# Attention scores in 64-row tiles and 1024-column units, inner-layer weights kept multiplied with the input maps, one side bank in a fused transformer kernel

### What does this kernel compute?

```python
def _recon(params, z):
    W1, b1, W2, b2 = params
    h = jax.nn.gelu(z @ W1.T + b1, approximate=False)
    return z + h @ W2.T + b2
def step(params, x):
    z = x @ t_k.T
    y = x @ t_v.T
    grads = jax.grad(loss_fn)(params, z, y)      # loss: mean((_recon(params, z) - y) ** 2)
    new_params = jax.tree_util.tree_map(lambda p, g: p - LR * g, params, grads)
    return new_params, _recon(new_params, x @ t_q.T)
# attention: q, k, v of the normed rows, rope on q and k, then
logits = einsum('bhqd,bhkd->bhqk', q, k) / sqrt(DH)      # DH = 64
logits = where((j > i) | (i - j > 128), -inf, logits)
attn = exp(logits - logaddexp(logsumexp(logits), attn_sink))
y = einsum('bhqk,bhkd->bhqd', attn, v)
x = x + (y @ proj_w + proj_b)
# then rmsnorm, gate, top 4 of 32 experts, sum of the weighted expert outputs
```

### Which lines change?

- **Scores.** Each head's keys lie in its own 64 rows (`kT`, no zeros). The two heads of a pair are multiplied as two products of 64 rows, in rows 0 to 63 and 64 to 127, into two PSUM banks. A unit is 1024 columns (two banks) instead of 512, there are 6 in an iteration instead of 12, and two such tiles instead of three single banks. Maxima are taken once for 1024 columns; exponentials, normalising, turning and values go by halves of 512 columns, 12 in an iteration. Each of these halves of the first 128 queries is normalised by one tensor_tensor instead of four tensor_scalars, and its values are two products of 256 columns instead of four of 128.
- **Inner layer.** `fast` holds W1 multiplied with the key map and with the query map, so z is not computed: the pre-activation comes from the normed input in one product. The weight gradient is formed against the input (`pull`) and multiplied by two fixed 128x128 matrices (`mats`). The bias is kept as a row in all partitions and its gradient is a product with ones. W2 W2 and dkv W2 are formed in each iteration, so the hidden gradient comes from the input and h without the residual's transpose.
- **Side bank.** Both side chains share one PSUM bank, `side`; the stages are put into other slots, and each waits for the reader of the stage before it. `hT` has two buffers.

The diff, cut to its core (most of the removed lines are left out, since the kernel before is shown above):

```diff
...
 def unit(u):
 
-
-    j, kind = u // 3, u % 3
+    g2, kind = u // 3, u % 3
     if kind < 2:
-        p = 2 * j + kind
-        return [p], True, slice(2 * p, 2 * p + 2)
-    return [2 * j, 2 * j + 1], False, slice(4 * j, 4 * j + 4)
+        return g2, [4 * g2 + 2 * kind, 4 * g2 + 2 * kind + 1], True
+    return g2, [4 * g2 + k for k in range(4)], False
+
+
+def half(v):
+
+    g2, pairs, second = unit(v // 2)
+    n = len(pairs) // 2
+    return g2, pairs[(v % 2) * n:(v % 2 + 1) * n], second
...
-        score = [ps(f"score{i}") for i in range(3)]
+        score = [ps(f"score{i}", 2) for i in range(2)]
         turned = [ps(f"turned{i}") for i in range(2)]
-        side_q, side_f, side_g = ps("side_q"), ps("side_f"), ps("side_g")
+        side_q, side = ps("side_q"), ps("side")
...
-            def scores(n, par, u):
-                A, ap, u, done = at_unit(n, par, u)
+            def scores(n, u):
+                A, ap, u, done = at_unit(n, u)
                 if not live(A):
                     return
-                pairs, second, _ = unit(u)
-                g2 = pairs[0] // 4
-                dst = score[u % 3]
+                g2, pairs, second = unit(u)
+                dst, b = score[u % 2], len(pairs)
                 if u == 0:
                     pe.wait_ge(s["qk_out"], A * CHUNKS + 4)
-                if u == 6 or (u == 2 and A == 0):
+                if u == 3:
                     pe.wait_ge(s["qk_out"], A * CHUNKS + CHUNKS)
-                after(pe, s["exped"], done - 3)
-                if second:
-                    mm(dst[:], m["ident_bf"][:], m["mask2"][:], start=True, stop=False)
-                    mm(dst[:], qT[:, ap, pairs[0], P:TOK], kpad[:, ap, g2, :, :], start=False, stop=True) \
-                        .then_inc(s["s_ps"], 1)
-                else:
-                    mm(dst[:], m["ident_bf"][:], m["mask1"][:], start=True, stop=False)
-                    for k, p in enumerate(pairs):
-                        ins = mm(dst[:, k * 2 * P:(k + 1) * 2 * P], qT[:, ap, p, 0:P], kpad[:, ap, g2, :, 0:P],
-                                 start=False, stop=(k == 1))
-                    ins.then_inc(s["s_ps"], 1)
...
+            def values(n, v):
+                A, ap, v, done = at_half(n, v)
                 if not live(A):
                     return
...
+                g2, pairs, second = half(v)
+                dst, pT = turned[v % 2], probT[:, v % 2, :]
                 pe.wait_ge(s["probT"], done)
...
+                if second:
+                    for k in range(2):
+                        for hh in range(2):
+                            g = 2 * g2 + hh
+                            ins = mm(dst[hh * DH:(hh + 1) * DH, 0:P], vv[:, ap, k, g * DH:(g + 1) * DH],
+                                     pT[:, (2 * hh + k) * P:(2 * hh + k + 1) * P], start=(k == 0), stop=(k == 1))
+                            if k == 1:
+                                ins.then_inc(s["y_ps"], 1)
+                else:
                     for hh in range(2):
                         g = 2 * g2 + hh
...
+                        mm(dst[hh * DH:(hh + 1) * DH, 0:2 * P], vv[:, ap, 0, g * DH:(g + 1) * DH],
+                           pT[:, hh * 2 * P:(hh + 1) * 2 * P], start=True, stop=True).then_inc(s["y_ps"], 1)
...
             def a_products(n, par):
                 F, O = n, n - 1
                 if not (live(F) or live(O)):
                     return
...
                 if live(F):
...
+                    pe.wait_ge(s["xT"], F + 1)
+                else:
+                    pe.wait_ge(s["place"], n - 4)
+                after(pe, s["w"], 2 * n)
+                if n == 0:
+                    pe.wait_ge(s["mats"], 2)
+                for t in range(TPS):
+                    tok = slice(t * P, (t + 1) * P)
+                    if live(F):
+                        ins = mm(side[:, t * HID:(t + 1) * HID], xnT[:, par, tok], fast[:, 0:HID], start=True, stop=True)
+                    if live(O):
+                        ins = mm(side[:, (TPS + t) * HID:(TPS + t + 1) * HID], xnT[:, 1 - par, tok],
+                                 fast[:, HID:2 * HID], start=True, stop=True)
+                if live(F):
+                    mm(side[:, 4 * HID:5 * HID], nat[:, 2 * P:], fast[:, W2], start=True, stop=True)
+                    ins = mm(side[0:HID + 1, 5 * HID:6 * HID], fast[:, W2B], fast[:, W2], start=True, stop=True)
                 ins.then_inc(s["a_ps"], 1)
...
+            def h_turn(n, par):
+                F, O = n, n - 1
+                if not (live(F) or live(O)):
+                    return
+                lo, hi = (0 if live(F) else TPS), (2 * TPS if live(O) else TPS)
+                if live(n - 4):
+                    pe.wait_ge(s["x2"], TPS * (n - 4) + TPS)
+                else:
+                    pe.wait_ge(s["G"], 2 * n + 2)
+                pe.wait_ge(s["gelu"], n + 1)
+                for k in range(lo, hi):
+                    ins = tr(side[0:HID + 1, k * P:(k + 1) * P], h[:, k, :], ident[:])
+                ins.then_inc(s["h_ps"], 1)
+            def residual(n, par):
                 F = n
                 if not live(F):
                     return
...
+                pe.wait_ge(s["G"], 2 * F + 2)
+                pe.wait_ge(s["hT2"], F + 1)
+                for t in range(TPS):
+                    dst, tok = side[:, TOK + t * HID:TOK + (t + 1) * HID], slice(t * P, (t + 1) * P)
+                    mm(dst, xnT[:, par, tok], gx[:], start=True, stop=False)
+                    mm(dst, hT2[:, tok], g2x[:], start=False, stop=True)
+                for t in range(TPS):
+                    tok = slice(t * P, (t + 1) * P)
+                    mm(side[:, tok], xnT[:, par, tok], dkvT[:], start=True, stop=False)
+                    ins = mm(side[:, tok], hT2[:, tok], fast2[:], start=False, stop=True)
+                ins.then_inc(s["r_ps"], 1)
...
             def gradients(n, par):
                 F, O = n, n - 1
                 if not live(F):
                     return
...
                 if live(O):
                     pe.wait_ge(s["x1"], O + 1)
...
+                else:
+                    pe.wait_ge(s["r"], F + 1)
+                    pe.wait_ge(s["da"], F + 1)
+                first, last = dict(start=True, stop=False), dict(start=False, stop=True)
+                mm(side[:, 5 * HID:6 * HID], xn[:, 0, :], da[:, 0, :], **first)
+                mm(side[:, 5 * HID:6 * HID], xn[:, 1, :], da[:, 1, :], **last).then_inc(s["pull_ps"], 1)
+                mm(side[:, W2B], r[:, 0, :], h[:, 0, :], **first)
+                mm(side[:, W2B], r[:, 1, :], h[:, 1, :], **last)
+                mm(side[:, B1], m["ones"][:], da[:, 0, :], **first)
+                mm(side[:, B1], m["ones"][:], da[:, 1, :], **last)
+                mm(side[0:HID + 1, TOK:TOK + P], h[:, 0, :], r[:, 0, :], **first)
+                mm(side[0:HID + 1, TOK:TOK + P], h[:, 1, :], r[:, 1, :], **last).then_inc(s["pull_ps"], 1)
+            def pulled(n, par):
+                F = n
+                if not live(F):
+                    return
+                pe.wait_ge(s["pull"], F + 1)
+                mm(side[:, 0:HID], mats[:, 0:P], pull[:], start=True, stop=True)
+                mm(side[:, HID:2 * HID], mats[:, P:2 * P], pull[:], start=True, stop=True).then_inc(s["g_ps"], 1)
...
+            def project(n, par, t):
+                B = n - 4
+                if not live(B):
+                    return
+                cols = slice(t * P, (t + 1) * P)
+                if t == 0:
+                    pe.wait_ge(s["x2"], TPS * B + 1)
+                elif live(n - 1):
+                    pe.wait_ge(s["a_tok"], n + 1)
+                    if live(n):
+                        pe.wait_ge(s["G"], 2 * n + 2)
+                else:
+                    after(pe, s["place"], B)
+                pe.wait_ge(s["yT"], B * HALVES + HALVES - 2 * t)
+                bias(side[:, cols], QKV, QKV + D)
+                for p in range(PAIRS):
+                    ins = mm(side[:, cols], yT[:, par, p, cols], m["wproj"][:, p, :], start=False,
+                             stop=(p == PAIRS - 1))
+                ins.then_inc(s["proj_ps"], 1)
...
-            side = {0: [x_turn, project(1, 0)], 1: [z_products, project(1, 1)], 2: [a_products, project(0, 0)],
-                    3: [z_rows, project(0, 1)], 5: [residual_cols], 6: [residual_rows, h2_turn],
-                    7: [hidden_grad, gate], 8: [output], 9: [ranks], 10: [gradients], 11: [norm_turn]}
...
+            early = {0: x_turn, 1: a_products, 3: h_turn, 4: residual, 5: output, 6: gradients, 7: pulled, 11: ranks}
+            late = {7: h2_turn, 8: gate, 9: norm_turn}
...
             def iteration(n, par):
...
+                for v in range(HALVES):
+                    if v in early:
+                        early[v](n, par)
+                    values(n, v - 1)
+                    if n == 2 and v == 0:
                         qkv(n, par, 0)
...
```

(189 more changed lines are left out.)

559 lines of the change are left out of this document (216 added, 343 removed).

### What did one profiled run look like?

One profiled execution on the slowest core, in us unless ns is written; L12 is line 12 of the kernel. 1 busy time (PEld: TensorE's weight loads), 2 busy tenths in 40 slices (PEclk: granted clock), 3 DMA queues, 4 the chain that ended last, 5 costly groups with the idle time before them and its releaser, 6 DMA issues. The chain is left out here.

```text
span 1215.3 us, 21473 instructions
## 1 busy us (share of the span) xinstructions
PE 1037.0 (85%) x6263; PEld 701.5 (58%) x6356; DVE 847.3 (70%) x3025; ACT 628.3 (52%) x2211; POOL 484.8 (40%) x644
## 2 busy tenths in 40 slices
PE   4889999999999999999999999999986398777610
PEld 2545666666666666666666666655554288666600
DVE  3448888879797888879798887978884344333307
ACT  1027565656656565666656565675663155444400
POOL 2221214243433334243433424343332357777760
PEclk8689999999999999999999999999999599999955
DMA  5800000000000000000000000000055244443119
GB/s 139 264 20 1 2 1 15 6 20 1 20 1 21 11 11 17 4 20 2 20 6 15 11 10 21 1 21 3 18 203 208 55 116 131 130 123 101 54 52 342
DMA packets 65541, 67.29 MB, mean 55 GB/s; under 512 B 14961, under 2 KB 50706, under 8 KB 65426
## 3 DMA queue, kind: packets, MB, share of 16 engines
q1 hardware_dynamic: 51858, 44.13, 12.3%
q0 software_dynamic: 9216, 19.68, 4.7%
q10 hardware_dynamic: 4352, 2.10, 0.6%
HBM read 30.34 MB, written 35.52 MB: 54 GB/s over the span
## 5 line engine op out<-in xcount | busy, mean ns | idle before, releaser
L1120 POOL TENSOR_TENSOR l_t_cos<-l_t_cos,l_t_sin 128x512 f32<-128x512 f32 (+1 forms) x96 | 104.2, 1086 | 423.9 <-DVE l_t_sin L818 423.8
L985 ACT ACTIVATE l_prob<-l_score,l_nm 128x256 f32<-128x256 f32 (+1 forms) x512 | 213.2, 440 | 1.6 <-DVE l_nm L686 1.5
L996 ACT COPY l_probT<-l_turned 128x512 f32<-128x512 f32 x192 | 112.8, 588 | 144.2 <-PE l_turned L377 143.4
L1314 POOL DMA_INDIRECT expert_out<-e_yo,e_dest x160 | 153.2, 957 | 69.4 <-issue 37.2
L679 DVE TENSOR_REDUCE l_mx<-l_score 128x2 f32<-128x512 f32 (+1 forms) x192 | 131.7, 686 | 67.6 <-PE l_score L361 55.3
L96 POOL DMA_INDIRECT expert_rows<-h,slot x128 | 126.8, 991 | 47.5 <-issue 34.6
L668 DVE TENSOR_SCALAR l_prob<-l_prob,l_rec 128x256 f32<-128x256 f32 (+1 forms) x512 | 136.7, 319 | 6.8
L377 PE MATMUL l_turned<-ident_sb,l_prob 128*128 128x128 f32 x768 | 122.3, 282 | 21.3 <-DVE l_prob L668 19.8
L361 PE MATMUL l_score<-l_kpad,l_qT 128*128 128x512 f32 x256 | 130.7, 592 | 3.1
L393 PE MATMUL l_turned<-l_probT,l_vv 128*64 128x128 f32 x1536 | 126.3, 285 | 2.0 <-ACT l_probT L996 2.0
L393 PEld LDWEIGHTS l_turned<-l_probT,l_vv 128*64 128x64 f32 x1536 | 79.9, 136 | 65.6 <-ACT l_probT L996 35.1
(11 more groups left out here) (237 smaller groups left out, 1963.5 us busy)
## 6 DMA issues: line engine op xcount, KB each, us to landing
expert_rows<-zeros SPq DMA_DIRECT2D x32, 350.0 KB
e_xt<-expert_rows SPq DMA_DIRECT2D x160, 70.0 KB
e_rows<-expert_out SPq DMA_DIRECT2D x16, 512.0 KB, 5.9
wup_sb<-in_wup SPq DMA_DIRECT2D x1, 4096.0 KB, 15.9
expert_out<-e_yo,e_dest POOLq DMA_INDIRECT x160
expert_rows<-zeros SPq DMA_DIRECT2D x32, 70.0 KB, 2.1
expert_rows<-h,slot POOLq DMA_INDIRECT x128, 2.3
out_x<-e_res ACTq DMA_DIRECT2D x16, 128.0 KB, 5.9
```

The costliest lines, as they stand in the source:

```text
L985: ins = A_.activation(prob[:, b, cols], score[u % 3][:, cols], ACT.Exp, bias=nm[:, b, j:j + 1], scale=0.125, accum_out=sums[:, b, j:j + 1])
L996: A_.copy(probT[:, u % 2, :], turned[u % 2][:]).then_inc(s["probT"], 1)
L1120: g.tensor_tensor(t_cos[:, c % 2, 0:w], t_cos[:, c % 2, 0:w], t_sin[:, c % 2, 0:w], ALU.add).then_inc(s["added"], 1)
L1314: g_.indirect_dma_start(m["ys"], bass.IndirectOffsetOnAxis(ap=dest[:, g % FOUND, j:j + 1], axis=0), yo[:, g % YO, j, :], None).then_inc(se ...
```

### How long did it take before?

| | |
|---|---|
| median of 3 runs | 1216.75 us (1215.88 to 1218.48) |
| the profiled execution's own time | 1217.1 us |
| its span in the profile | 1215.3 us |
| PE busy | 1037.0 us, 85% |
| DVE busy | 847.3 us, 70% |
| ACT busy | 628.3 us, 52% |
| POOL busy | 484.8 us, 40% |
| PEld (weight loads, beside PE) | 701.5 us, 58% |

### Did it help?

Slower: a run takes 12.5% more time than it did.

The kernel after takes 1367.27 us (median of 10 runs, 1357.45 to 1375.56), the kernel before beside it 1215.66 us: a ratio of 1.1246, with a 95% interval of 1.1211 to 1.1281. It is 12.5% slower, where 5% faster was forecast.

The account below looks back on a forecast made before the run. TensorE (PE) was taken as the bound: 46 us of work with 3.5 of waits, 49.3 us an iteration, 4 less in about 16.5 iterations: 66 us, with 2 us more for setup. That gave 1152 us, 8 in 10 between 1118 and 1198.

Parts of the forecast that it names:

- two products of 64 rows overlap: Score products: the two 64-row halves of the array overlap as its column halves do, 5.2 us less in an iteration.
- The forecast for no overlap at all: Score products: without any overlap of the two 64-row halves, the kernel's time would be near 1225 us; no separate chance given.
- PE's work falls to 46 us in an iteration: TensorE: work of 51.8 us in a 53.3 us iteration falls to 46 through scores, values and inner chain.
- the remaining stages: PE's work besides scores: values of the first queries give 0.4 us, the shorter inner chain about 0.5.
- DVE's work falls to 41 or 42 us: VectorE: 45 us in an iteration falls to 41 to 42, with fewer maxima, fewer small es operations and copies saved.
- waits come to 3.5 us in an iteration: PE: DVE and the one side bank set a wait in most slots, 3.5 us, where before 1.5 us was lost.
- the clock stays at full speed: PE: the stretch before ran at full clock, and the forecast used its durations, with no term for a slower clock.
- The strongest other way, waits at the shared bank: PE: ten shared-bank handovers cost 0.8 us each, giving 55.5 us an iteration, about 1250 us; slower overall had chance 0.09.

### Why was the prediction wrong?

The forecast was 1152 us; measured were 1367.27 us against 1215.66 us. The main cause is that the score products come too late for the maxima that read them. The changed kernel takes scores in units of 1024 columns, in two tiles, issues a unit at the end of an odd slot and reads its maxima in the next slot. VectorE (DVE) stands idle for them 49.5 us of 240, and then does maxima, rope and side work nearly in one piece while TensorE (PE) waits for it. With one line changed, so that the scores are issued one slot earlier, the kernel took 1238.63 us (a single run): 129 of the 152 us were gone, and the maxima waited 0.0 us.

Step by step:

- **That two products of 64 rows overlap: right.** The forecast was 5.2 us less for scores in an iteration, inferred from the values products, which already share the array by columns. A unit of 1024 columns took 1.07 us from start to start instead of 1.90, 5.0 us less in an iteration. The page TensorEngine Tiling (Array Packing) of the Trainium skill gives up to 2x for such a pair in its section Overview. The trace agrees, with 1.78. With the tiles alone undone the changed kernel took 1421.27 us, 54 us more. So the tiles were a gain even there. The forecast for no overlap at all, near 1225 us, does not come out of its own terms: 5.2 us more in an iteration make 54.7 us with its 3.5 us of waits, 1.4 us more than its 53.3 in about 16.5 iterations, so about 1240 us.
- **That PE's work falls to 46 us in an iteration: off by 2.6 us.** With the clock held up by products that compute nothing, put into PE's waits, its own work was 48.6 us beside 52.7 us before. 0.9 us of the miss is the start of the sum: the forecast counted 54 es operations in 240 us as 4.5 iterations of 53.3 us with 51.8 us of work, while the starts of iterations lie 54.26 us apart. The rest is the saving, 4.1 us instead of about 6. The tiles gave 5.0 us; the remaining stages, for which 0.9 us less was forecast, together cost 0.9 us more. Why is not shown. The rewritten inner chain has fewer steps, but its products of 32 columns take 0.34 us each where two kinds alternate (503.33 to 504.68 us for four), nearly as much as those of 128 columns (0.41 us).
- **That DVE's work falls to 41 or 42 us: right.** It was 41.5 us (42.0 over whole iterations). But the amount of DVE's work did not set the pace; when each piece of it could start did.
- **That waits come to 3.5 us in an iteration: this step failed.** They came to 11.5 us. The forecast named DVE and the one side bank as causes of waits, but put them at a round number over the 1.5 us of before, and did not follow, for the new order, when a score product ends, when the maxima that read it can start, and which stage of PE waits for what DVE does behind them. Before, every slot had the maxima of 512 columns and their es, and the scores came at the start of that slot. After, the scores come at the same place in slots, but every second slot has no maxima and the others have those of 1024 columns, es, rope and mostly a side stage. A sum of busy times can't show that.
- **That the clock stays at full speed: taken for granted, and wrong.** The sum used durations at a granted clock of 1.00. Behind waits of 1.7 to 3.8 us the mean clock of stretches of 4 us fell to 0.50 to 0.82, and it was 0.89 over the 240 us. With filler products in the waits it was 0.99 and the kernel took 1310.38 us (a single run), 57 us less, with idle time and fillers together as long as the idle time had been. So about 4.8 us in an iteration were lost to the slow clock, which is itself a consequence of the waits. The Trainium skill says on its page TensorE: Matmul & The Clock Gate, in part 1, that "the default state is throttled, and activity releases the throttle". The trace agrees: the clock fell behind PE's waits, and stayed up when the waits were filled with products.
- **The strongest other way, waits at the shared bank: the right direction, the wrong cause.** It put 8 us of waits and 1250 us to ten handovers at the shared bank. The waits did stand in front of side stages (for DVE's results for the routing 3.8 and 2.2 us, for its update of the weights 1.8, for the inner layer's pre-activation 1.7 in an iteration). But with those stages moved behind the turning of the probabilities, and the scores left late, the kernel took 1342.01 us, 25 us less, and PE waited for the normalising and the rope instead. So the stages were mostly where DVE's lateness was met, not what made it.

The account of one iteration, 64.86 us instead of 54.26: PE's own work -4.1 us (52.7 to 48.6), waits +9.9 (1.6 to 11.5), slow clock +4.8, which is +10.6 us.

What stays open is why the changed kernel with the scores one slot earlier and those four side stages behind the turning, 1224.44 us in a single run, is no faster than the one before although its PE has about 4 us less to do in an iteration. Over five whole iterations its PE was idle 4.5 us, 3.0 more than before, and busy 50.1 us, 1.5 more than the 48.6 us at full clock; its granted clock was 0.95. That takes the gain back, but what causes the waits that are left is not shown. The one side bank is a suspect, since it puts both chains in one row, but it was not tried by itself. Nor were units of 512 columns with 64-row tiles, the rewritten inner layer alone, or the kernel before with its scores one slot earlier.

### What carries over to other kernels?

In a software pipeline over engines that run in order, follow each product from its issue to its reader, and on to the stage that waits for what the reader's engine does next. Do it in microseconds and not in slots: here the scores stood no closer to their maxima in slots than before, but units of twice the size, read in every second slot, bunched DVE's work behind them. Where the buffers allow it, try the issue one slot earlier; here that was worth 129 us. A saving in busy time counts only in part while such waits set the pace: the 80 us of PE's work that the tiles saved were worth 54 us in the changed kernel and 36 us in the one with scores and side stages moved. Where TensorE will have new waits of 2 us or more, add the slow clock behind them to the sum.

### What did the runs show of the hardware?

- Products that compute nothing made the changed kernel 57 us faster (1367.27 to 1310.38 us, a single run): fillers of 7.9 us in an iteration lifted the granted clock from 0.89 to 0.99, and with the 3.5 us still idle took as long as the 11.5 us of idle time before them.
- Two products of 64 rows of float32 in different banks overlapped to 1.78 times the speed of full-height ones with 256 columns (1.07 us a unit instead of 1.90), and to 1.74 times with 128 columns (1.09 us).
- Which VectorE operation runs beside GpSimd's rope addition moved with the order. Normalising 512 columns in one tensor_tensor took 0.69 us alone, but 1.58 us where it started during that addition (445.23 us, the addition from 444.99 to 446.26), and a pair of tensor_scalars 1.45 us (519.43) instead of 0.62. Four tensor_scalars of 128 columns took 0.87 to 0.93 us before, so the joined operation's mean of 0.91 us gave nothing.
